# A mixture-of-experts layer: one-hot rows of the slot table in fp16 with the choice innermost, and a ring of 32 fetched row tiles

## What was changed

The one-hot rows are laid out with the choice k innermost, both sides of each comparison are fp16 (the constants are repeated four times by GpSimd in an earlier stage), and there are four buffers of them in place of two; ScalarE waits for its own comparison alone, TensorE for both. The normed rows are made and stored before the choices are worked out, in two halves; the expert of each slot tile is worked out inside the one-hot loop. The ring of fetched tiles has 32 places (16 of them in the space of an earlier layer's bias), the fetches are awaited in groups of 2, 2, 4 and then 8, and near the end 4 and 3. The ring of gathered token tiles has four places, the order of gathers and fetches near the end of the loop is one to one, where it was two to one, and the additions in the loop come a little further apart. In the diff, cut to its core, H_hot counts two for each token tile.

```diff
-        TPAD = HT
+        TPAD, NHOT = HT, 4
...
-                    ("hot_lo", (2, TOP * P // 2)), ("hot_hi", (2, TOP * NJ // 2)),
-                    ("hot_at", (2, TOP * NJ // 2)), ("ej", (1,))])
+                    ("hot_lo", (NHOT, TOP * P // 2)), ("hot_hi", (NHOT, TOP * NJ // 2)),
+                    ("hot_at", (NHOT, TOP * NJ // 2)), ("ej", (1,))])
...
-        HOT_LO = MW["hot_lo"].bitcast(F16).rearrange("p j (k n) -> p j k n", k=TOP)
-        HOT_AT = MW["hot_at"].bitcast(F16).rearrange("p j (k n) -> p j k n", k=TOP)
-        HOT_HI = MW["hot_hi"].bitcast(F16).rearrange("p j (k n) -> p j k n", k=TOP)
+        HOT_LO = MW["hot_lo"].bitcast(F16).rearrange("p j (n k) -> p j n k", k=TOP)
+        HOT_AT = MW["hot_at"].bitcast(F16).rearrange("p j (n k) -> p j n k", k=TOP)
+        HOT_HI = MW["hot_hi"].bitcast(F16).rearrange("p j (n k) -> p j n k", k=TOP)
...
-        LO16, HI16 = HK["lo"].bitcast(F16), HK["hi"].bitcast(F16)
+        LO16, HI16 = (HN[k].bitcast(F16).rearrange("p (n k) -> p n k", k=TOP) for k in ("lo", "hi"))
...
-        NFS, NBB = 4, 3
+        NFS, NBB = 4, 4
...
-        FETCH_GROUPS = [range(0, 2), range(2, 4)] + [range(j, min(j + 4, NJT)) for j in range(4, NJT, 4)]
+        FETCH_AT = (0, 2, 4, *range(8, NJT - 7, 8), NJT - 7, NJT - 3, NJT)
+        FETCH_GROUPS = [range(a, b) for a, b in zip(FETCH_AT, FETCH_AT[1:])]
+        FETCH_ROWS = bias_sb.rearrange("p j n -> p (j n)")[:, 0:NT * D].rearrange("p (r d) -> p r d", d=D)
+        fetched = lambda j: hall[:, j % (2 * NT), :] if j % (2 * NT) < NT else FETCH_ROWS[:, j % (2 * NT) - NT, :]
...
-        FETCH_AHEAD = NJ1 + 21
-        IN_LOOP = {NJ1 + 14 + t * (TOP + 1) + k: (t, k) for t in range(NBB) for k in range(TOP)}
+        FETCH_AHEAD = NJ1 + 23
+        IN_LOOP = {NJ1 + at + k: (t, k) for t, at in enumerate((14, 20, 25)) for k in range(TOP)}
...
-            pe.wait_ge(sem("H_step"), 4)
-            nc.tensor.transpose(EJ_ROW, MW["ej"], ident).then_inc(sem("H_table_ps"), 1)
...
-                pe.wait_ge(sem("H_hot"), t + 1)
+                pe.wait_ge(sem("H_hot"), 2 * t + 2)
...
-                    mm = nc.tensor.matmul(ps[:, INV_B, 0:NJ], HOT_LO[:, t % 2, k, :], HOT_HI[:, t % 2, k, :],
+                    mm = nc.tensor.matmul(ps[:, INV_B, 0:NJ], HOT_LO[:, t % NHOT, :, k], HOT_HI[:, t % NHOT, :, k],
                                           start=t == 0 and k == 0, stop=t == NT - 1 and k == TOP - 1)
                 mm.then_inc(sem("H_inv_ps"), 1)
+                if t == NHOT:
+                    pe.wait_ge(sem("H_step"), 4)
+                    nc.tensor.transpose(EJ_ROW, MW["ej"], ident).then_inc(sem("H_table_ps"), 1)
...
-                    mm = nc.tensor.transpose(ps[:, XT_B[j % 2], c * P:(c + 1) * P], hall[:, j % NT, c * P:(c + 1) * P], ident)
+                    mm = nc.tensor.transpose(ps[:, XT_B[j % 2], c * P:(c + 1) * P], fetched(j)[:, c * P:(c + 1) * P], ident)
...
+            act.wait_ge(sem("H_step"), 1)
+            for t in range(NT):
+                nc.scalar.activation(hall[:, t, :], x[:, t, :], ACT.Identity, bias=MW["nm"][:, t:t + 1],
+                                     scale=rstd[:, t, :]).then_inc(sem("xn_ready"), 1)
...
-                nc.scalar.activation(hall[:, t, :], x[:, t, :], ACT.Identity, bias=MW["nm"][:, t:t + 1],
-                                     scale=rstd[:, t, :]).then_inc(sem("xn_ready"), 1)
-            for t in range(NT):
-                act.wait_ge(sem("H_hot"), t + 1)
-                if t >= 2:
-                    act.wait_ge(sem("H_inv_ps"), t - 1)
-                nc.scalar.activation(HOT_HI[:, t % 2], HOT_AT[:, t % 2], ACT.Copy, scale=MW["id"][:, t:t + 1]
+                act.wait_ge(sem("H_hot"), 2 * t + 1)
+                if t >= NHOT:
+                    act.wait_ge(sem("H_inv_ps"), t - NHOT + 1)
+                nc.scalar.activation(HOT_HI[:, t % NHOT], HOT_AT[:, t % NHOT], ACT.Copy, scale=MW["id"][:, t:t + 1]
                                      ).then_inc(sem("H_hot_scaled"), 1)
...
+            link(ve.tensor_reduce(MW["pcol"], pk["const"]["before"], AX.X, ALU.add))
+            link(ve.tensor_scalar(MW["pcol"], MW["pcol"], -1.0, float(P - 1), ALU.mult, ALU.add))
+            link(ve.tensor_scalar(MW["id"], slots[:, 0:NT], float(P), MW["pcol"], ALU.mult, ALU.add))
+            norm_std_dve(dve, "H", WHOLE)
+            ve.scalar_tensor_tensor(out=MW["nm"], in0=mean[:, :, 0], scalar=-1.0, in1=rstd[:, :, 0], op0=ALU.mult,
+                                    op1=ALU.mult).then_inc(sem("H_step"), 1)
...
-            norm_std_dve(dve, "H", WHOLE)
-            ve.scalar_tensor_tensor(out=MW["nm"], in0=mean[:, :, 0], scalar=-1.0, in1=rstd[:, :, 0], op0=ALU.mult,
-                                    op1=ALU.mult).then_inc(sem("H_step"), 1)
...
-            link(ve.tensor_reduce(MW["pcol"], pk["const"]["before"], AX.X, ALU.add))
-            link(ve.tensor_scalar(MW["pcol"], MW["pcol"], -1.0, float(P - 1), ALU.mult, ALU.add))
-            link(ve.tensor_scalar(MW["id"], slots[:, 0:NT], float(P), MW["pcol"], ALU.mult, ALU.add))
...
-            link(ve.tensor_scalar(hi, hi, -MAGIC, None, ALU.add))
-            link(ve.scalar_tensor_tensor(out=lo, in0=hi, scalar=-float(P), in1=u4, op0=ALU.mult, op1=ALU.add))
+            link(ve.tensor_scalar(hi16, hi, -MAGIC, None, ALU.add))
+            link(ve.scalar_tensor_tensor(out=lo16, in0=hi16, scalar=-float(P), in1=u4, op0=ALU.mult, op1=ALU.add))
...
-                if t >= 2:
-                    dve.wait_ge(sem("H_inv_ps"), t - 1)
-                wide = lambda v, n: v.rearrange("p (k o) -> p k o", o=1).to_broadcast([P, TOP, n])
-                loose(ve.tensor_tensor(HOT_LO[:, t % 2], LO16.rearrange("p (o n) -> p o n", o=1).to_broadcast([P, TOP, P]),
-                                       wide(lo[:, t, :], P), ALU.is_equal))
-                ve.tensor_tensor(HOT_AT[:, t % 2], HI16.rearrange("p (o n) -> p o n", o=1).to_broadcast([P, TOP, NJ]),
-                                 wide(hi[:, t, :], NJ), ALU.is_equal).then_inc(sem("H_hot"), 1)
-                if t == NT // 2:
+                if t >= NHOT:
+                    dve.wait_ge(sem("H_inv_ps"), t - NHOT + 1)
+                over_n = lambda v, n: v[:, t, :].rearrange("p (o k) -> p o k", o=1).to_broadcast([P, n, TOP])
+                ve.tensor_tensor(HOT_AT[:, t % NHOT], HI16, over_n(hi16, NJ), ALU.is_equal).then_inc(sem("H_hot"), 1)
+                ve.tensor_tensor(HOT_LO[:, t % NHOT], LO16, over_n(lo16, P), ALU.is_equal).then_inc(sem("H_hot"), 1)
+                if t == 1:
+                    tile_experts()
+                if t == NT - 3:
...
-            pool.wait_ge(sem("rows_out"), 48)
+            pool.wait_ge(sem("rows_out"), 64)
...
-                turned = [j - NT + 1] if j >= NT else []
+                turned = [j - 2 * NT + 1] if j >= 2 * NT else []
...
-                gp.indirect_dma_start(out=hall[:, j % NT, :], out_offset=None, in_=hall_rows[:, :],
+                gp.indirect_dma_start(out=fetched(j), out_offset=None, in_=hall_rows[:, :],
...
                 fetch(j)
-                for t, k in early[2 * (j - FETCH_AHEAD):2 * (j - FETCH_AHEAD) + 2]:
-                    back(t, k)
-            for t, k in early[2 * (NJT - FETCH_AHEAD):]:
+                back(*early[j - FETCH_AHEAD])
+            for t, k in early[NJT - FETCH_AHEAD:]:
...
-            sp.wait_ge(sem("xn_ready"), NT + done("H", "xn_ready"))
-            sp.dma_start(hall_rows.rearrange("(t p) d -> p t d", p=P), hall[:, :, :]).then_inc(sem("rows_out"), 16)
+            for b in range(B):
+                sp.wait_ge(sem("xn_ready"), (b + 1) * HT + done("H", "xn_ready"))
+                sp.dma_start(hall_rows.rearrange("(t p) d -> p t d", p=P)[:, b * HT:(b + 1) * HT], hall[:, b * HT:(b + 1) * HT, :]
+                             ).then_inc(sem("rows_out"), 16)
```

More of the change, by code:

```diff
@@ L2021, in route_dve @@
             running(RT["tie_pad"])
-            dve.sem_inc(sem("D_tie"), 1)
+            dve.sem_inc(sem("D_marked"), 1)
             link(ve.tensor_tensor(RT["sure"], RT["n"], over_t(RT["gstar"]), ALU.is_lt))
@@ L2030, in route_dve @@
             running(RT["sel_pad"])
-            dve.sem_inc(sem("D_sel"), 1)
+            dve.sem_inc(sem("D_marked"), 1)
             link(ve.tensor_scalar(RT["unsel"].rearrange("p (b t) -> p b t", b=B), RT["sel"][:, 0:B], -1.0, 1.0, ALU.mult, ALU.add))
@@ L2052, in prefix @@
                                  skip_group_check=True).then_inc(sem("D_prefix"), 1)
-            pe.wait_ge(sem("D_tie"), 1)
+            pe.wait_ge(sem("D_marked"), 1)
             prefix(RT["tie"], 1)
-            pe.wait_ge(sem("D_sel"), 1)
+            pe.wait_ge(sem("D_marked"), 2)
             prefix(RT["sel"], 2)
@@ L2404, in build @@
         MB = big[:, :].rearrange("p (e n) -> p e n", e=NE)
-        TPAD = HT
+        TPAD, NHOT = HT, 4
         MW = carve([("pr", (NT, NE)), ("gt", (NT, NE)), ("eq", (NT, NE)), ("cum", (NT, NE)), ("mcs", (NT, NE)), ("nm", (NT,)),
```

(46 more changed lines are left out.)

## What the kernel has to compute

```python
def _L3_ffn_ref(hidden_states, gate_w, w1, w3, w2):
    N_EXPERTS, TOP_K = 16, 4
    x = hidden_states.reshape(-1, h)
    logits = jnp.einsum('th,eh->te', x, gate_w)
    probs = jax.nn.softmax(logits, axis=-1)
    topk_w, topk_idx = jax.lax.top_k(probs, TOP_K)
    topk_w = topk_w / jnp.sum(topk_w, axis=-1, keepdims=True)
    one_hot = (topk_idx[..., None] == jnp.arange(N_EXPERTS)).astype(topk_w.dtype)
    scores = jnp.einsum('tk,tke->te', topk_w, one_hot)
    g = jnp.einsum('th,ehi->tei', x, w1)
    u = jnp.einsum('th,ehi->tei', x, w3)
    act = jax.nn.silu(g) * u
    expert_out = jnp.einsum('tei,eih->teh', act, w2)
    out = jnp.einsum('teh,te->th', expert_out, scores)
...
x = x + jnp.tanh(g_ffn[3]) * _L3_ffn_ref(_layernorm(x, axis=-1), L3_ffn_gate_w, L3_ffn_w1, L3_ffn_w3, L3_ffn_w2)
```

## Where the time went without the edit

| What | us |
|---|---|
| Median of 3 runs (1407.36 to 1411.47) | 1408.15 |
| The profiled execution, its own time | 1399.73 |
| its span | 1397.9 |
| gate logits done, VectorE starts on the choices (L2598) | at 1158.93 |
| first one-hot comparison (L2661) | at 1173.60 |
| first fetch issued (L2762) | at 1194.33 |
| first expert tile's product (L2518) | at 1200.29 |
| last gather for the output issued (L2770) | at 1390.54 |
| GpSimd, one indirect DMA / idle between two of a row | 0.961 / 0.30 |
| ScalarE, scaling of one set of one-hot rows (L2570) | 0.562 |
| TensorE, four products of one token tile (L2499) | 0.42 |

### Profiler output for the unedited kernel

How to read it: one execution, slowest core, us unless ns; L and a number is a source line. 1 busy time by engine, 2 the same in 40 slices (tenths; PEclk the granted TensorE clock), 3 DMA queues, 4 the chain that set the end, 5 groups by cost and what they waited for, 6 DMA issues and landing times.

```text
span 1397.9 us, 22454 instructions
## 1 busy us (share of the span) xinstructions
PE 1153.6 (83%) x8559; PEld 875.5 (63%) x8559; DVE 891.8 (64%) x2233; ACT 523.9 (37%) x1160; POOL 250.4 (18%) x219
## 2 busy tenths in 40 slices
PE   5888889987799989796689989999798893799820
PEld 4666678876347644664356678888466672688710
DVE  5889843237836745897373566445799988465543
ACT  2544533334326753551151531233244435333300
POOL 0007124400140000000201000000000000676756
PEclk9999989997699999998899999999899996799965
DMA  9200044400000000300000054000022201365644
GB/s 323 121 1 2 2 128 135 135 37 0 1 0 1 2 1 10 113 1 1 23 1 23 1 140 152 0 0 1 0 74 74 74 1 60 116 184 168 178 133 119
DMA packets 59825, 88.75 MB, mean 63 GB/s; under 512 B 21299, under 2 KB 50733, under 8 KB 56909
## 3 DMA queue, kind: packets, MB, share of 16 engines
q1 hardware_dynamic: 52285, 67.05, 14.8%
q0 software_dynamic: 7440, 20.33, 5.2%
HBM read 60.60 MB, written 26.76 MB: 62 GB/s over the span
## 4 chain that ended last, share of the span: by engine, by line
PE 53%; DVE 25%; issue 11%; ACT 6%; POOL 4%; DMA 1%; SPq 0%; POOLq 0%; DVEq 0%; ACTq 0%
PE ps L2518 5%; PE ps L1376 4%; PE ps L771 4%; PE ps L784 4%; PE ps L1889 3%; POOL pack_F L2770 3%; DVE work L594 3%; PE ps L2532 2%; PE ps L1903 2%; DVE work L585 2%; DVE work L584 2%; PE ps L372 2%; PE ps L1962 2%; DVE work L576 2%; PE ps L358 1%
## 5 line engine op out<-in xcount | busy, mean ns | idle before, releaser
L2762 POOL DMA_INDIRECT hall<-hall_rows,tile_idx x79 | 75.9, 961 | 375.2 <-DVE tile_idx L2670 344.9
L1824 ACT ACTIVATE work<-ps,work 128x256 f32<-128x256 f32 x128 | 58.8, 472 | 85.3 <-DVE work L1712 85.3
L345 PE MATMUL ps<-hall,work 128*128 128x308 f32 x256 | 80.3, 439 | 10.6 <-DVE work L559 5.0
L2518 PE MATMUL ps<-big,work 128*128 x316 | 84.5, 391 | 0.0
L372 PE MATMUL ps<-work,hall 78*32 78x128 f32 (+1 forms) x2048 | 69.2, 275 | 11.7 <-DVE work L595 8.6
L467 ACT COPY work<-ps 78x1024 f32<-78x1024 f32 (+1 forms) x64 | 64.2, 1003 | 37.7 <-PE ps L358 36.5
L372 PEld LDWEIGHTS ps<-work,hall 78*32 78x32 f32 (+1 forms) x2048 | 52.3, 109 | 36.0 <-ACT work L467 22.3
L358 PE MATMUL ps<-pack_const,work 128*78 128x128 f32 (+1 forms) x512 | 70.3, 282 | 2.4 <-issue 2.4
L594 DVE RECIPROCAL work<-ps 128x128 f32<-128x128 f32 x64 | 60.8, 950 | 13.7 <-PE ps L372 13.3
L2770 POOL DMA_INDIRECT pack_F<-expert_rows,back_idx x64 | 61.5, 961 | 29.4 <-issue 18.0
L2674 DVE TENSOR_TENSOR work<-work,ps 128x128 f32<-128x128 f32 x79 | 22.9, 290 | 68.6 <-ACT work L2579 68.5
(11 more groups left out here) (509 smaller groups left out, 2680.2 us busy)
## 6 DMA issues: line engine op xcount, KB each, us to landing
expert_rows<-work SPq DMA_DIRECT2D x39, 256.0 KB, 2.6
masked_bias<-hall SPq DMA_DIRECT2D x8, 1232.0 KB, 5.2
dpack<-masked_bias SPq DMA_DIRECT2D x8, 1232.0 KB, 5.6
hall<-in_fside SPq DMA_DIRECT2D x8, 616.0 KB, 7.4
dpack<-in_pack_D SPq DMA_DIRECT2D x1, 4115.0 KB, 16.5
hall_rows<-hall SPq DMA_DIRECT2D x2, 2048.0 KB, 10.1
big<-in_w SPq DMA_DIRECT2D x4, 1024.0 KB, 12.2
big<-in_pack_B SPq DMA_DIRECT2D x1, 2052.0 KB, 10.9
```

The lines of the kernel that those rows point to most:

```text
L345: mm = nc.tensor.matmul(o, A["qT"][:, c, b * P:(b + 1) * P], KV["kbd"][:, c, b, k * 4 * SC:(k + 1) * 4 * SC], start=True, stop=True)
L2518: mm = nc.tensor.matmul(ps[:, GU_B[j % 2], 0:2 * INTER], MW["xT"][:, j % 2, c * P:(c + 1) * P], big[:, bass.ds(at + c * 2 * INTER, 2 * INT ...
L2762: gp.indirect_dma_start(out=hall[:, j % NT, :], out_offset=None, in_=hall_rows[:, :], in_offset=bass.IndirectOffsetOnAxis(ap=tile_idx[:, j ...
```

## Timing with the edit

Faster: a run takes 1.1% less time than it did.

The changed kernel takes 1391.38 us (median of 4 runs, 1390.12 to 1393.48) against 1407.76 us before (median of 4, 1406.63 to 1411.47). The ratio is 0.9885, 95% interval 0.9857 to 0.9913: 16.4 us less, within 12 and 20.

A forecast was written before the change was run, and what follows sets the result against it. The last layer was taken as three chained stages, each with another bound, VectorE setting the slot table's pace. 9 + 11 - 4 = 16 us off, 1408 to about 1392 us, 8 times in 10 between 1386 and 1400.

The forecast's parts named there:

- The two terms of the loop: Expert loop: a new stall of about 4 us at its start; about 6 us off at its end, where TensorE starved.
- The table's term: Slot table: fp16 comparisons at about 425 and 325 ns, 9 us less up to the first fetch.
- the end's: End of the expert loop and tail: starving removed, about 6 us, and fewer gathers left, 5 us; together some 11 us off.
- The groups of eight: Start of the expert loop: tile 8 now needs fetch 15, a new stall of about 4 us; later groups ahead of need.
- the ring's term: End of the expert loop: 32 places take away TensorE's 4.58 us of starving and the slow tiles after it, about 6 us.
- The tail: After the expert loop: four token buffers and fewer waits leave about 36 gathers for 40, 5 us less.
- The slower side: Table 27 us for 20 from strided one-hot columns, low clock for eight tiles after tile 8: 1416 us; slower at 0.03.

## Afterwards

### Why the prediction was right, and where it wasn't

The forecast was 1392 us, the sum of three terms: 9 us less in the slot table, 11 less at the end, 4 more at the start of the expert loop. Measured were 1391.38 us, 16.4 less than before. By the traces the last layer gained 14.5 us: 9.6 in the table, 11.0 at the end (6.4 in the loop, 5.0 behind it, less 0.4 in the last stretch) and -6.2 at the start of the loop. The two terms of the loop are read against a third kernel: with tiles 8 to 23 awaited in fours it has neither stall, and its loop takes 137.41 us, for 143.83 before and 143.60 in the changed kernel. The table's term came true for the reason given; one half of the end's came true by luck, as told below.

**The main cause is the slot table.** With the slot table's edits alone the last layer took 231.9 us, for 241.8 before and 227.3 with everything, and the program 0.9931 of before (0.9892 to 0.9970). In that stage VectorE set the pace. The first fetch waited for sixteen pairs of comparisons; these fell from 690 and 484 ns to 421 and 321, where 425 and 325 were forecast from the price of a 16-bit sum. From the first comparison to the first fetch it took 12.05 us for 20.73. With four buffers kept and the comparisons made slow again (682 and 482 ns) it took 18.68 us: their speed carries 6.6 us. With two buffers and fast comparisons it took 14.49 us: the two further buffers carry 2.4. (Each is what is lost when it alone is undone, so they needn't add up to 8.7.) The 0.9 us ahead of the first comparison go with the work that was moved from there, the norms to an earlier wait and the experts' numbers into the loop; this was not tried by itself.

**The groups of eight cost, as forecast, but more: 6.2 us and not 4.** The forecast had the wait right: the product behind tile 8's turn started at 1215.06, 5.15 us after the one ahead of it, where 1.63 is the loop's pace, so 3.5 us were lost, against about 4. It left out what follows: the granted clock fell to 0.50, the level of 1.2 GHz, and the next two tiles cost 2.7 us more. Of this term only the size was off, and it depends on the execution: in another kernel with the same stall the clock stayed at full speed, and the price was 3.5 us (last section). With tiles 8 to 23 awaited in fours, the only edit, the loop took 137.41 us for 143.60 and the program 1385.11 us: in this trace the grouping gave away 6.2 us. No later group was waited for, as forecast.

**The end of the loop: right sum, wrong cause.** The forecast said that the ring of 32 takes away the 4.58 us for which TensorE starved, with the slow tiles after it some 6 us. That step failed. With the ring of 32 as the only edit to the loop, TensorE still starved 4.34 us; with a ring of 16 and all else of the change it did not starve there at all. The last eleven fetches of the kernel before were not short of a place, as GpSimd's timeline of it shows (start us, length us, instruction, idle before and releaser):

```profile
1286.71 0.94 POOL L2762 DMA_INDIRECT hall<-hall_rows,tile_idx  x1 [2.21 <-PE ps L2510]
1287.96 0.95 POOL L2770 DMA_INDIRECT pack_F<-expert_rows,back_idx  x1 [0.30 <-issue]
1289.21 0.95 POOL L2770 DMA_INDIRECT pack_F<-expert_rows,back_idx  x1 [0.30 <-issue]
1290.46 0.95 POOL L2762 DMA_INDIRECT hall<-hall_rows,tile_idx  x1 [0.30 <-issue]
...
1324.85 1.13 POOL L2762 DMA_INDIRECT hall<-hall_rows,tile_idx  x1 [0.30 <-issue]
```

The first of them stands behind the wait for the stores of 48 tiles. It went out 92.4 us after the first fetch, and 92.6 us with 32 places and nothing else changed in the loop. Each of the others stood behind two gathers of 1.25 us, so that they went out 3.75 us apart, where TensorE takes one every 1.63 us; the last one, at 1324.85, landed as TensorE's wait ended at 1328.66. In the changed kernel nine fetches stand behind the stores and not eleven, with one gather between two of them, and the last goes out 20 us after the first for 38. That freed them; how much of it is the one gather and how much the two fetches moved ahead was not tried apart. That the ring's term had the right size all the same was luck: the same change also edits the order. The larger ring is worth 1.2 us, in the tail: with 16 places and all else of the change the layer took 228.5 us for 227.3.

**The tail: 5 us forecast, 5.0 measured, and for the stated reason.** The last 32 gathers start 7.9 us after the last product for 12.9. With three buffers of gathered tiles in place of four, and all else of the change, they start 13.2 us after it.

**Where the loop's gain went.** From the first fetch to the last product it is 143.8 us before and 143.6 after: what the end gained (6.4 us), the start gave back (6.2). A reader of the two totals alone would say that the ring, the groups and the order do nothing.

The slower side, that TensorE's loads and products on strided one-hot columns take four times as long and the clock stays low for eight tiles, didn't come: products on columns with a stride of four took 251 ns each for 254 before, loads 121 ns for 122, both at a granted clock of 0.50, and the stall at tile 8 slowed two tiles.

The Trainium skill, page "VectorE: DVE Perf Modes", section "What auto-detection actually checks", says that the engine takes the doubled mode of two operands if every tensor is 16-bit with step of one. The traces agree: 421 and 321 ns for the comparisons of 512 and 320 columns with both conditions met, 682 ns for the one of 512 with one fp32 operand, 482 ns for the one of 320 with one operand repeated at stride 0 in the innermost dimension.

### What to carry to other kernels

Where one small operand is broadcast against a long one, put the broadcast in an outer dimension, so that the short side's own elements run innermost, and make both sides 16-bit: either alone brought nothing here (682 ns for 690, 482 for 484). A semaphore (the counter that a reader waits on) for a group of transfers delays the first of the group to the landing of its last: size groups by how far the issuer is ahead of the reader at that point, small at the start, larger later. And when a fetch comes late, look first at what stands ahead of it in the issuer's program order before adding buffers.

### What the runs showed of the hardware that I had not expected

The same stall can leave the clock up or pull it down. In the changed kernel and in the one with three buffers of gathered tiles TensorE waited 3.09 and 3.23 us for the same fetch, with the same work ahead of it (the two differ only in code that runs later). Busy time of the engines and granted clock by stretch, the changed kernel first, then the other, both aligned on the start of the stall (PEclk is the third column from the right, 1.00 is 2.4 GHz and 0.50 is 1.2 GHz):

```profile
core 0: us, PE busy (x) PEld busy (x) DVE busy (x) ACT busy (x) POOL busy (x), PEclk, DMA share, GB/s
...
1210.00:1213.00 3.00, 1.48 (x8) 0.93 (x6) 1.73 (x7) 0.65 (x2) 2.20 (x3) 1.00 0.62 191
1213.00:1216.00 3.00, 1.43 (x5) 1.25 (x6) 0.00 (x0) 0.37 (x1) 2.28 (x3) 0.63 0.32 100
1216.00:1219.00 3.00, 3.00 (x10) 2.34 (x9) 1.24 (x4) 0.65 (x2) 2.39 (x3) 0.50 0.47 130
1219.00:1222.00 3.00, 3.00 (x13) 2.31 (x13) 1.02 (x4) 0.65 (x2) 2.09 (x4) 0.73 0.59 182
```

```profile
1202.30:1205.30 3.00, 1.49 (x8) 0.94 (x7) 1.74 (x7) 0.65 (x2) 2.20 (x3) 1.00 0.62 190
1205.30:1208.30 3.00, 1.28 (x7) 1.05 (x8) 0.00 (x0) 0.37 (x1) 2.28 (x3) 1.00 0.32 100
1208.30:1211.30 3.00, 3.00 (x18) 2.58 (x17) 1.97 (x8) 1.30 (x4) 2.39 (x3) 1.00 0.54 154
1211.30:1214.30 3.00, 3.00 (x18) 2.53 (x17) 1.74 (x8) 1.12 (x4) 2.09 (x4) 1.00 0.58 194
```

After the stall the changed kernel ran at 0.50 and the other at 1.00; this is the 2.7 us by which the other's loop was shorter (140.90 for 143.60). The kernels with a ring of 16 and with slow comparisons fell to 0.50 after 3.23 and 3.14 us and stayed there about as long as the changed one. With two one-hot buffers the wait was 3.12 us and the clock, 0.53 in the next 3 us, was back at 0.90 in the 3 us after them; that stall cost 5.1 us by the starts of the products behind it. So a wait of about 3 us has prices from 3.5 to 6.2 us here, and which it is isn't settled by its length; what decides it is open. It also means that the loop times of single traces can differ by some 3 us where the code that runs up to there is the same.
